# A two-layer transformer step with routed experts: weight turns moved into attention, layer 1's dense steps split over two batches of experts, batch 0 loaded first

### Which function is being tuned?

```python
x = L0_attn_hidden_states                       # (4, 1024, 128)
xn = _layernorm(x, axis=-1)
x = x + _L0_attn_ref(xn, ...) + _L0_ffn_ref(xn, ...)
xn = _layernorm(x, axis=-1)
x = x + _L1_attn_ref(xn, ...) + _L1_ffn_ref(xn, ...)
return x

# layer 0: softmax attention over the tokens, 16 heads of 8; experts silu(gate) * up, 128 -> 2 x 128 -> 128
# layer 1: attention over the head channels (8 x 8 scores per head), weights w_q, w_k, w_v, w_o normalised by row
q = mp_normalize(q, axis=(3,))
k = mp_normalize(k, axis=(3,))
scores = jnp.einsum('bnsh,bnsk->bnhk', q, k / np.sqrt(S))
attn = jax.nn.softmax(scores, axis=3)
o = jnp.einsum('bnhk,bnsk->bnsh', attn, v)
# layer 1 experts: 128 -> 512 -> 128, gelu, top 2 of 8
topk_values, topk_indices = jax.lax.top_k(router_logits, TOP_K)
h1 = jax.nn.gelu(jnp.einsum('bth,efh->btef', x, w1) + b1, approximate=False)
expert_outputs = jnp.einsum('btef,ehf->bteh', h1, w2) + b2
```

### What does the change do?

Batch 0's input is loaded first and normalised before the small set-up work on DVE; only the matrices of layer 0's attention and the two routers are transposed before the batches are projected. The remaining seven groups (layer 0's expert weights, layer 1's projections) are transposed beside the maxima of the second half unit. Of the 16 groups of layer 1's expert weights, 12 are transposed in attention's last two half units, copied out by DVE, and four beside layer 0's experts in the places of steps 13 and 14. Batch 0's steps 13 to 25 leave the end of layer 0. In layer 1, batch b's experts carry batch b's own steps 13 to 25 in slots 0 to 10 and the next batch's steps 0 to 12 in slots 10 to 19; slots 20 to 25 carry none.

```diff
@@ -305,18 +305,29 @@
             return groups

         N_SETUP = len(setup_groups())
-        MP_BANK = N_SETUP
         assert N_SETUP == 7
-        F_GROUPS, F_RING = 2 * NCH // 4, 6
+        N_LATE, LATE_BANK = N_SETUP, A_BANK + A_RING
+        LATE_RING = 8 - LATE_BANK
+        F_GROUPS, F_TAIL, F_RING, F_PAIR = 2 * NCH // 4, 12, A_RING, 2

         TURNS = N_GROUPS // 2
         BESIDE = TURNS - 8
-        U0 = 2 * (TURNS - BESIDE)
-        U_BIAS = U0 + F_GROUPS // 2
-
-        def f_groups(u):
-
-            return range(2 * (u - U0), min(2 * (u - U0 + 1), F_GROUPS))
+
+        ROUTED = 13
+        beside_mine = ((13,), (14,), (15, 16), (17,), (18, 19), (20,), (21,), (22,), (23,), (24,), (25,))
+        beside_next = ((0,), (1,), (2, 3), (4,), (5, 6), (7,), (8,), (9,), (10, 11), (12,))
+
+        def beside1(b, u):
+
+            steps = [(b, w) for w in beside_mine[u]] if u < len(beside_mine) else []
+            v = u - len(beside_mine) + 1
+            if 0 <= v < len(beside_next) and b + 1 < B:
+                steps += [(b + 1, w) for w in beside_next[v]]
+            return steps
+
+        def f_beside(u):
+
+            return range(F_TAIL + 2 * (u - ROUTED), F_TAIL + 2 * (u - ROUTED) + 2) if u in (ROUTED, ROUTED + 1) else ()

...
@@ -326,10 +337,11 @@

         @block.sync
         def _(sp):
-            for b in range(B):
-                sp.dma_start(x_sb[:, b * NT:(b + 1) * NT, :], x_view[:, b * NT:(b + 1) * NT, :]).then_inc(x_loaded, 16)
+            sp.dma_start(x_sb[:, 0:NT, :], x_view[:, 0:NT, :]).then_inc(x0_loaded, 16)
             for c, w in enumerate((Wq, Wk, Wv, Wo)):
                 sp.dma_start(mat_raw[:, c, :], w).then_inc(mats_loaded, 16)
+            for b in range(1, B):
+                sp.dma_start(x_sb[:, b * NT:(b + 1) * NT, :], x_view[:, b * NT:(b + 1) * NT, :]).then_inc(x_loaded, 16)
             sp.dma_start(w1_raw, w1.rearrange("e (c p) d -> p (e c) d", p=P)).then_inc(exp0_loaded, 16)
             sp.dma_start(w2_raw, w2.rearrange("e d f -> d e f")).then_inc(exp0_loaded, 16)
...
                 act.wait_ge(gap_ready[layer], b + 1)
...
+            deviation(0, 0)
+            act.wait_ge(mp_steps, 1)
+            act.activation(mp_st[:, 0:4], mp_st[:, 0:4], ACT.Sqrt).then_inc(mp_roots, 1)
+            act.wait_ge(wT_ready, 1)
+            act.activation(matT[:, 0:2, :].rearrange("p c (a d h) -> p (c a) h d", d=HD, h=HH),
+                           psum[:, 0, 0:2 * D].rearrange("p (a h d) -> p a h d", d=HD, h=HH), ACT.Copy)
+            act.activation(matT[:, 2:4, :], psum[:, 0, 2 * D:4 * D].rearrange("p (c n) -> p c n", c=2), ACT.Copy).then_inc(wT_copied, 1)
+            act.wait_ge(wT_ready, 2)
+            for dst, at in ((WgT, 0), (routerT, E)):
+                act.activation(dst[:, :], psum[:, 1, at:at + dst.shape[1]], ACT.Copy).then_inc(wT_copied, 1)
             act.wait_ge(biases_ready, 1)
+
...
+            for i in range(N_LATE):
+                act.wait_ge(wT_ready, 2 + i + 1)
+                bank = LATE_BANK + i % LATE_RING
+                if i == N_LATE - 1:
+                    act.activation(mpT[:, :, :].rearrange("p a b -> p (a b)"), psum[:, bank, 0:3 * D], ACT.Copy).then_inc(wT_copied, 1)
+                else:
+                    act.activation(setup_groups()[i + 1][1].rearrange("p a b -> p (a b)"), psum[:, bank, :], ACT.Copy).then_inc(wT_copied, 1)
...
@@ -788,10 +799,10 @@
             def layer1(b, last):
                 for u in range(TILES + 2):
                     experts1_step(b, u)
-                    if not last:
-                        layer1_step(b + 1, u)
-                        if u == TILES:
-                            turned_rows1(b + 1, 0)
+                    for c, w in beside1(b, u):
+                        layer1_step(c, w)
+                    if not last and u == TILES:
+                        turned_rows1(b + 1, 0)
...
@@ -804,7 +815,10 @@
                     if not first:
                         experts0_out(i - 1, j)
                     if beside is not None:
-                        layer1_step(0, beside + j)
+                        for w in f_beside(beside + j):
+                            copy_weights(w)
+                        if beside + j < ROUTED:
+                            layer1_step(0, beside + j)
...
@@ -815,10 +829,6 @@
             for j in range(2):
                 experts0_out(TURNS - 1, j)

-            for u in range(U0, TILES + 2):
-                for i in f_groups(u):
-                    copy_weights(i)
-                layer1_step(0, u)
             turned_rows1(0, 0)
...

             pe.wait_ge(consts, 7)
             pe.wait_ge(mats_loaded, 16 * 8)
-            pe.wait_ge(exp0_loaded, 32)
-            for i, (tiles, _) in enumerate(setup_groups()):
+
+            def turn_setup(bank, tiles):
+
                 for k, tile in enumerate(tiles):
-                    t = pe.transpose(psum[:, i, k * P:(k + 1) * P], tile, ident[:, :])
+                    t = pe.transpose(psum[:, bank, k * P:(k + 1) * P], tile, ident[:, :])
                 t.then_inc(wT_ready, 1)
-            pe.wait_ge(mp_steps, 2)
-            for k, c in enumerate((0, 1, 3)):
-                t = pe.transpose(psum[:, MP_BANK, k * D:(k + 1) * D], mp_raw[:, c, :], ident[:, :])
-            t.then_inc(wT_ready, 1)
+
+            def turn_late(i):
+
+                if i == 0:
+                    pe.wait_ge(exp0_loaded, 32)
+                if i >= LATE_RING:
+                    pe.wait_ge(wT_copied, 3 + i - LATE_RING + 1)
+                if i == N_LATE - 1:
+                    pe.wait_ge(mp_steps, 2)
+                turn_setup(LATE_BANK + i % LATE_RING,
+                           setup_groups()[i + 1][0] if i + 1 < N_SETUP else [mp_raw[:, c, :] for c in (0, 1, 3)])
+
+            turn_setup(0, setup_groups()[0][0])
             pe.wait_ge(small_loaded, 192)
-            pe.wait_ge(wT_copied, 1)
-            pe.transpose(psum[:, 0, 0:E], wg_raw[:, :], ident[0:E, 0:E])
-            pe.transpose(psum[:, 0, E:2 * E], router_raw[:, :], ident[0:E, 0:E]).then_inc(wT_ready, 1)
-            pe.wait_ge(wT_copied, N_SETUP + 3)
+            pe.transpose(psum[:, 1, 0:E], wg_raw[:, :], ident[0:E, 0:E])
+            pe.transpose(psum[:, 1, E:2 * E], router_raw[:, :], ident[0:E, 0:E]).then_inc(wT_ready, 1)
+            pe.wait_ge(wT_copied, 3)
...
@@ -907,7 +926,25 @@
             for y in range(AHEAD):
                 for j in range(NA):
                     max_block(0, y, j, y == 0)
+                    if y and j % GH == GH - 1 and j // GH < N_LATE:
+                        turn_late(j // GH)
+            pe.wait_ge(wT_copied, 3 + N_LATE)
             turn_max(0, 0)
+
+            def turn_weights(i):
+
+                ring = F_RING if i < F_TAIL else F_PAIR
+                bank = A_BANK + i % F_RING if i < F_TAIL else 6 + i % F_PAIR
+                if i == 0:
+                    pe.wait_ge(f_loaded, 32)
+                    pe.wait_ge(amax_done, B * Z * NA)
+                if i == F_TAIL:
+                    pe.wait_ge(ranks_copied[1], 1)
+                if i not in (0, 1, 2, F_TAIL, F_TAIL + 1):
+                    pe.wait_ge(fT_copied, i - ring + 1)
+                for k, tile in enumerate(f_group(i)[0]):
+                    t = pe.transpose(psum[:, bank, k * P:(k + 1) * P], tile, ident[:, :])
+                t.then_inc(fT_ready, 1)
...
+                        if last and z >= Z - AHEAD and (z - Z + AHEAD) * KT + s < F_TAIL:
+                            turn_weights((z - Z + AHEAD) * KT + s)
...
@@ -1119,10 +1150,10 @@
                 experts = []
                 for u in range(TILES + 2):
                     experts1_step(b, u, experts)
-                    if not last:
-                        layer1_step(b + 1, u)
-                        if u == TILES:
-                            turn_rows1(b + 1, 0)
+                    for c, w in beside1(b, u):
+                        layer1_step(c, w)
+                    if not last and u == TILES:
+                        turn_rows1(b + 1, 0)
...
                     if beside is not None:
-                        layer1_step(0, beside + j)
+                        for w in f_beside(beside + j):
+                            turn_weights(w)
+                        if beside + j < ROUTED:
+                            layer1_step(0, beside + j)
...
-            pe.wait_ge(f_loaded, 32)
-            for u in range(U0, TILES + 2):
-                for i in f_groups(u):
-                    turn_weights(i)
-                layer1_step(0, u)
             pe.wait_ge(fT_copied, F_GROUPS)
...
+            def small_work():
...
+                t.then_inc(mp_steps, 1)
...
-            dve.wait_ge(x_loaded, 16 * B)
-            dve.wait_ge(filled, 4)
-            dve.wait_ge(consts, 7)
             def normalised(b):
+
+                if b:
+                    dve.wait_ge(x_loaded, 16 * (B - 1))
+                else:
+                    dve.wait_ge(x0_loaded, 16)
```

(57 more changed lines are left out.)

### Where does the old version spend its time?

How to read it: one execution, slowest core, us unless ns; L and a number is a source line. 1 busy time by engine, 2 the same in 40 slices (tenths; PEclk the granted TensorE clock), 3 DMA queues, 4 the chain that set the end, 5 groups by cost and what they waited for, 6 DMA issues and landing times.

```text
span 1299.5 us, 27039 instructions
## 1 busy us (share of the span) xinstructions
PE 1167.4 (90%) x9360; PEld 568.2 (44%) x9393; DVE 904.0 (70%) x2086; ACT 841.1 (65%) x1530; POOL 345.9 (27%) x628
## 2 busy tenths in 40 slices
PE   2888999999999999999999998989889999999990
PEld 2531222222222222222222223778767777777770
DVE  3778999999999999999999950254554253644021
ACT  2422878888887888888878787334656466465440
POOL 4331010121210302112103032040724547632404
PEclk9865999999999999999999999989989999999995
DMA  9331000000100101001000311444312322321312
GB/s 321 131 129 39 8 27 28 20 24 27 43 27 3 43 28 35 16 21 43 28 2 18 111 39 42 114 126 110 111 46 61 89 66 78 92 77 49 98 34 73
DMA packets 84859, 80.37 MB, mean 62 GB/s; under 512 B 10590, under 2 KB 70294, under 8 KB 84729
## 3 DMA queue, kind: packets, MB, share of 16 engines
q1 hardware_dynamic: 75004, 61.42, 15.6%
q0 software_dynamic: 8192, 16.79, 4.4%
q10 hardware_dynamic: 1536, 0.43, 0.2%
HBM read 42.53 MB, written 35.69 MB: 60 GB/s over the span
## 4 chain that ended last, share of the span: by engine, by line
PE 54%; DVE 28%; ACT 5%; issue 5%; POOL 3%; DMA 3%; SPq 1%; POOLq 0%; DVEq 0%; ACTq 0%
DVE mpart L1399 22%; PE psum L925 11%; PE psum L959 10%; PE psum L1113 5%; PE psum L1091 5%; PE psum L898 5%; PE psum L1104 3%; PE psum L1010 3%; PE psum L1146 2%; POOL v_all L571 2%; PE psum L938 1%; PE psum L1164 1%; ACT probs L707 1%; PE psum L1094 1%; PE psum L1076 1%
## 5 line engine op out<-in xcount | busy, mean ns | idle before, releaser
L1399 DVE TENSOR_REDUCE mpart<-psum 128x1 f32<-128x512 f32 x1024 | 628.1, 683 | 17.1 <-PE psum L898 16.0
L692 ACT ACTIVATE probs<-psum 128x512 f32<-128x512 f32 x1024 | 551.9, 596 | 116.2 <-PE psum L959 109.2
L898 PE MATMUL psum<-ring 51*128 51x512 bf16 x1024 | 364.6, 399 | 27.9 <-DVE mpart L1399 18.8
L959 PE MATMUL psum<-ring 51*128 51x512 bf16 x1024 | 320.8, 384 | 5.0 <-DMA ring<-nmT 4.7
L925 PE MATMUL psum<-probs,v_all 128*9 128x256 f32 x4096 | 311.6, 382 | 0.4 <-ACT oT L680 0.4
L504 POOL TENSOR_TENSOR pool_pause<-ident 128x1 f32<-128x1 f32 x172 | 35.0, 204 | 610.4 <-DVE mx L1406 554.7
L707 ACT ACTIVATE probs<-psum 128x512 f32<-128x512 f32 x168 | 97.9, 595 | 134.8 <-PE psum L1104 82.0
L571 POOL DMA_INDIRECT v_all<-outs_dram,row_of x128 | 122.9, 960 | 177.6 <-DMA outs_dram<-probs 134.1
L898 PEld LDWEIGHTS psum<-ring 51*128 51x128 bf16 x1024 | 87.1, 93 | 154.7 <-DVE mpart L1399 151.1
L959 PEld LDWEIGHTS psum<-ring 51*128 51x128 bf16 x1024 | 67.5, 93 | 198.2 <-ACT probs L692 160.7
L925 PEld LDWEIGHTS psum<-probs,v_all 128*9 128x9 f32 x4096 | 64.4, 88 | 149.9 <-issue 98.3
(11 more groups left out here) (204 smaller groups left out, 1014.8 us busy)
## 6 DMA issues: line engine op xcount, KB each, us to landing
probs<-rows_dram SPq DMA_DIRECT2D x48, 256.0 KB, 3.0
outs_dram<-probs SPq DMA_DIRECT2D x48, 256.0 KB, 2.4
rows_dram<-ring SPq DMA_DIRECT2D x12, 512.0 KB, 6.2
qk_parts_dram<-attn SPq DMA_DIRECT2D x8, 768.0 KB, 3.6
ring<-qk_parts_dram SPq DMA_DIRECT2D x64, 96.0 KB
ring<-qk_parts_dram SPq DMA_DIRECT2D x64, 64.0 KB
x_sb<-_attn_hidden_states_dram SPq DMA_DIRECT2D x4, 512.0 KB, 7.0
ring<-qk_parts_dram SPq DMA_DIRECT2D x64, 32.0 KB
```

The costliest lines, as they stand in the source:

```text
L692: act.activation(probs[:, step % PSLOTS, h, :], psum[:, S_BANK + n % S_RING, :], ACT.Exp).then_inc(exp_done, 1)
L898: pe.matmul(psum[:, A_BANK + j % A_RING, :], ring[rows, g, 0, h % HH, q0:q0 + P], ring[rows, g, 1, h % HH, kh * BANK:(kh + 1) * BANK], sta ...
L959: pe.matmul(psum[:, S_BANK + n % S_RING, :], ring[rows, g, 1, h % HH, s * P:(s + 1) * P], ring[rows, g, 0, h % HH, half * QH:(half + 1) * ...
L1399: return dve.tensor_reduce(mpart[:, y % 2, kh, h, qt:qt + 1], psum[:, A_BANK + j % A_RING, :], AX.X, ALU.max).then_inc(amax_done, 1)
```

### How fast was the old version?

| what | value |
|---|---|
| median of 3 runs (lowest to highest) | 1300.45 us (1299.96 to 1301.75) |
| the profiled execution: its own time, and its span | 1301.36 us, 1299.5 us |
| busy share of the span | PE 90%, DVE 70%, ACT 65%, POOL 27% |
| the chain of waits, by engine | PE 54%, DVE 28%, ACT 5%, issue 5%, POOL 3%, DMA 3% |
| load of a group of rows (256 KB), issue to landing | 3.0 us, median of 48 |

### What did the forecast say?

Alternating limits were TensorE (attention's last half units, layer 1's batches), DVE's maxima near the start and routing transfers between batches. Terms +37, +12, +10, -2, -9 and -4 summed to +44: 1344 us, 8 chances in 10 between 1323 and 1360.

### Faster or slower?

The edit cost 7.0% of the run time.

The changed kernel takes 1396.22 us (median of 4 runs, 1393.29 to 1398.93) where the kernel before takes 1301.1 us (median of 4): 95 us slower, the difference of the medians (1.073 times). The ratio on record, worked out over the single runs of both kernels, is 1.0703, with a 95% interval of 1.066 to 1.0747. The time lies outside the forecast range. The profiled execution took 1397.86 us, with a span of 1396.0 us.

What follows compares the result with a forecast made beforehand.

Steps and rivals of the forecast that it cites:

- the next batch's rows would come too late: Layer 1's batch boundaries: sending starts near 70 us, landing near 95, TensorE wants rows near 82; 12.5 us idle at each.
- the routing wait: Three boundaries between layer 1's batches: TensorE idles 12.5 us at each for the next batch's rows, +37.
- the sum took the slots to cost what they cost before: Layer 1's batches: 84 us with steps beside, 62 without, 2.4 us a slot; bare slots 20 to 25 last 14 us.
- The last batch: Layer 1's last batch now carries steps 13 to 25, half of the 22 us between 84 and 62: +12.
- Ahead of layer 1: Before layer 1's experts: transposes in attention +10, layer 0's batches -2, the removed stretch -9, the start -4.
- The start: Kernel start: transposes and a wait for late loads go, about -8; up to half returns beside the first maxima: -4.
- Layer 0's experts: Batches of layer 0: steps 13 to 15 leave them for four groups of transposes, -2.
- the stretch of dense steps that the change removes: Before layer 1: its own stretch goes, but batch 0's sends hold first rows until about 938; start near 939, -9.
- The twelve groups of weights in attention's last half units: Attention's last half units, TensorE busy 11.66 of 12 us: twelve groups of weight transposes at 0.9 us each add +10.
- the first cause: Layer 1's boundaries: the largest term, a new wait because rows can be sent only after step 12, now slot 19; +37.

### Why was the prediction wrong?

The main cause is the new order of layer 1's dense steps, the work beside its experts: the steps that route the next batch moved from slots 0 to 12 of a batch's 26 to slots 10 to 19, and the batch's own steps took slots 0 to 10. With the old order put back alone, layer 1's experts took 317.7 us, as in the kernel before (318.2), where the changed kernel takes 412.1. Half of the loss is the late routing: with only the loads of rows freed from the sends (they took the rows of batch 0, sent long before), layer 1 took 364.9 us and the kernel 1345.07 us instead of 1396.22.

- **That the next batch's rows would come too late was right, with its size.** The prediction put sends near 70 us of a batch and a wait of 12.5 us at each of the three boundaries between batches. In the trace TensorE waits 12.7 us there. Sends start 83 us into the batch and TensorE arrives at 94 us, both some 12 us later than forecast because the slots ahead grew, so the wait between them is the forecast one; from the first send to the first turn of the rows pass 24 us.
- **What the wait does to TensorE's clock was missing.** Behind 12.7 us of idling the first four transposes and eight matmuls run at a granted clock of 0.50, and the first slot at 0.66, that is at 1.2 GHz for much of it. The Trainium skill, "TensorE: Matmul & The Clock Gate", Part 1, says that an idle TensorE is gated to half its clock; the 0.50 behind the wait agrees. The run with freed loads gave back 37.4 us of idle time and 9.8 us of busy time over layer 1. With TensorE kept busy by 112 dummy transposes at each boundary the first slot took 2.96 us at 1.00 instead of 4.30. So the routing wait is worth 47 us and not 37.
- **The step that failed most: the sum took the slots to cost what they cost before.** It added nothing for the three batches beyond the wait at their ends. With the loads freed, and so without that wait, they still took 283.1 us instead of 254.1, 29.0 more. Steps 15 and 16 now share a slot, and step 17, which needs them, stands in the next one, so TensorE waits 4.4 us for DVE in every batch, 17.5 us in four, and the matmuls behind that wait take 3.79 us instead of 2.05. This stands in no row of the kernel before; it could have been read from the diff, where dependent steps share a slot. Setting 15 and 16 apart removed that wait (1.2 us left) and made others at step 23 and at the next batch's step 0, 14.3 us together: the kernel took 1398.48 us, no less.
- **The last batch: +12 was forecast, +20.3 came** (64.0 to 84.3 us). The work has the forecast size: TensorE's busy time there, with the clock at 0.98, was 75.7 us in the run with freed loads, 12.6 more than before. That the term met it is partly luck. The prediction halved the 22 us between a batch with steps, 84, and one without, 62. Half of that is 11 and not 12, and the 62 us are the length of a window cut 2 us short of the batch; half of the true difference (84.2 to 64.0) is 10.1. The rest of the 20.3 is waits and clock.
- **What is left beside the routing,** 46.7 us of layer 1 in the run with freed loads, is 24.2 us more idle time and 22.5 us more busy time. Of the busy time 12.6 are the last batch's extra work, and 9.9 the same instructions of the first three batches at clocks of 0.95 to 0.98. The idle time is the packing's: with the loads freed and one dense step a slot, it fell from 38.7 to 28.8 us over layer 1, 12 of them a new wait at the boundaries, for the list that the routing's last step writes. So some 17 us were left besides, against 14.5 in the kernel before. That kernel took 1340.96 us, as the new wait and the clock behind it took most of the gain; an order without either wait was not run.
- **Ahead of layer 1 a gain of 5 us was forecast, a loss of 2.6 came.** The start gained 6.8 us up to the first maxima and 3.2 after the late transposes (forecast 4). Layer 0's experts gave 4.3 us (forecast 2), and the stretch of dense steps that the change removes gave 7.1 (forecast 9): batch 0's rows indeed held TensorE for 11.5 us. The twelve groups of weights in attention's last half units cost 5.0 us and not 10, as their price was read at the wrong place: 24 transposes took 5.37 us in the set-up, but 24 of layer 1's expert weights took 2.78 us in the kernel before, ahead of layer 1. By that pace, an estimate, twelve groups take 5.6 us. What turned the sign is 12.2 us in the half units of attention between, whose instructions the change does not touch; another run of the same attention took them in 601.5 us instead of 612.0, and the last part says what is known of that.

So the direction and the first cause were right, and the forecast size was less than half: +44, where +95 was measured. The forecast priced the new wait at the boundary by its length alone, left out the clock behind it, and saw no waits among the packed steps.

### What carries over to other kernels?

When a step that feeds a transfer moves later, count the slots between it and the first use against the transfer's whole latency, here 24 us from the first send to the first use of the rows, where the slots between offered 11. Price a new idle gap of TensorE above its length: here the first 2.6 us behind a wait of 12.7 ran at half the clock. Look for dependent steps that now share a slot or stand in neighbouring ones. Setting one wait right only moved it, in both spacings that were tried. And take the price of an operation from the stage in which it will run: here transposes of one shape cost twice as much in the set-up.

### What did the runs show that was not expected?

The same half units of attention take one of two lengths in different executions. Half unit 9 of 0 to 31 (the second of batch 1, with routing steps of layer 0 on DVE), read from the copy of output 8 to that of output 9, took 23.27 us in the kernel before and 25.82 in the changed one, with 199 and 198 matmuls in the trace. Windows of it, of the kernel before and after:

```profile
319.40:342.70 23.30, 21.21 (x199) 5.97 (x198) 22.73 (x67) 17.92 (x36) 1.80 (x10) 1.00 0.06 19
```

```profile
317.50:343.30 25.80, 23.93 (x198) 5.84 (x198) 23.25 (x67) 17.96 (x36) 3.22 (x13) 0.87 0.09 25
```

The clock is 1.00 in one and 0.87 in the other. The change alone does not set it: six more kernels were run with the attention of the changed kernel, and of these seven, each traced once, four took 23.3 us for this half unit (the one with the old order of dense steps at a clock of 1.00) and three 25.8. From the output of half unit 0 to that of 28 the kernel before took 599.8 us and the seven 601.5 to 612.7, the changed kernel itself 612.0. Seven further runs of the kernel before spread from 1297.72 us at a mean clock of 0.956 to 1311.46 at 0.942, so it varies too; as its half units were read from one trace, whether the change makes the longer form more frequent is not shown. Differences of whole times below some 12 us therefore say little, and the readings here go by layer 1's own length. The Trainium skill, "TensorE: Matmul & The Clock Gate", Part 1, says of a kernel's start that the point at which the clock changes differs from run to run; these traces show a like difference amid the work, 1.00 in one execution and 0.87 in another.

Transposes of 128 by 128 tiles went at one of two paces. In the kernel before, ahead of layer 1, 24 took 2.78 us, 0.12 us each, at a clock of 1.00; the 112 of the identity took 0.11 us each, also at 1.00. In the changed kernel four took 1.11 us beside the first maxima, at a clock of 0.50, and 0.66 us in attention's last half unit, at 1.00:

```profile
931.66 2.78 PE L998 MATMUL psum<-ident,kept 128*128 128x128 f32 x24
```

```profile
94.85 1.11 PE L847 MATMUL psum<-ident,probs 128*128 128x128 f32 x4
...
806.40 0.66 PE L946 MATMUL psum<-ident,kept 128*128 128x128 f32 x4
```

The 24 of the set-up in the kernel before took 5.37 us, 0.22 us each. The profile shows a clock of 1.00 there too, so why they went at the slower pace stays open.
